# The rank passes' counting products on TensorE, each issued as four products of 32 rows

**Profile.** How to read it: one execution, slowest core, us unless ns; L and a number is a source line. 1 busy time by engine, 2 the same in 40 slices (tenths; PEclk the granted TensorE clock), 3 DMA queues, 4 the chain that set the end, 5 groups by cost and what they waited for, 6 DMA issues and landing times.

```text
span 4644.3 us, 136942 instructions
## 1 busy us (share of the span) xinstructions
PE 4446.2 (96%) x53052; PEld 2196.5 (47%) x53052; DVE 2307.4 (50%) x10628; ACT 1912.3 (41%) x7133; POOL 361.0 (8%) x351
## 2 busy tenths in 40 slices
PE   9888898999999999999999999999999998799999
PEld 7444554444444444444444444344446745555554
DVE  6424313666666666666666666566632524511111
ACT  0010111566666555666666555455531502111111
POOL 0000001000000222000000232013210001000000
PEclk9998899999999999999999999999999999799999
DMA  2000101620000000000000000000003302011111
GB/s 72 25 34 23 49 28 73 189 85 0 9 0 0 1 2 3 3 0 0 0 0 0 2 2 5 0 1 2 1 26 89 77 32 71 30 46 64 55 64 38
DMA packets 49646, 139.42 MB, mean 30 GB/s; under 512 B 25496, under 2 KB 33455, under 8 KB 38171
## 3 DMA queue, kind: packets, MB, share of 16 engines
q1 hardware_dynamic: 39325, 113.73, 7.5%
q0 software_dynamic: 10208, 24.08, 2.6%
HBM read 114.92 MB, written 22.60 MB: 30 GB/s over the span
## 4 chain that ended last, share of the span: by engine, by line
PE 93%; DVE 5%; ACT 1%; issue 1%; POOL 0%; DVEq 0%; ACTq 0%; POOLq 0%
PE PS L1007 48%; PE PS L724 32%; PE PS L1001 4%; PE PS L1063 3%; PE PS L810 2%; PE PS L1141 1%; PE PS L755 1%; PE PS L1191 1%; PE PS L1131 1%; PE PS L1121 1%; ACT BUF L1286 1%; DVE stats L1588 0%; PE PS L783 0%; DVE BUF L1684 0%; POOL BUF L599 0%
## 5 line engine op out<-in xcount | busy, mean ns | idle before, releaser
L1007 PE MATMUL PS<-BUF,ls_hid 128*1 128x256 f32 x40000 | 2310.0, 380 | 4.8 <-DVE ls_hid L2013 4.7
L1007 PEld LDWEIGHTS PS<-BUF,ls_hid 128*1 128x1 f32 x40000 | 927.3, 84 | 1182.4 <-DVE ls_hid L2013 209.8
L1983 DVE STREAM_TRANSPOSE ls_turn<-PS 128x192 f32<-128x192 f32 x1250 | 478.4, 383 | 547.1 <-PE PS L1007 547.0
L1405 ACT ACTIVATE ls_th<-ls_pr 128x1 f32<-128x1 f32 x2500 | 600.8, 287 | 100.9
L724 PE MATMUL PS<-ring,BUF 128*125 128x512 f32 (+1 forms) x1440 | 619.4, 589 | 23.2 <-DVE BUF L1729 5.8
L724 PE MATMUL PS<-BUF,ring 128*128 128x512 f32 (+1 forms) x2176 | 597.2, 436 | 2.3 <-ACT BUF L1286 1.4
L724 PEld LDWEIGHTS PS<-BUF,ring 128*128 128x128 f32 x2176 | 331.7, 192 | 274.3 <-issue 272.3
L2013 DVE SCALAR_TENSOR_TENSOR ls_hid<-ls_gate,ls_th 128x1 f32<-128x1 f32 x2500 | 345.1, 149 | 233.6 <-ACT ls_th L1405 214.4
L724 PEld LDWEIGHTS PS<-ring,BUF 128*125 128x125 f32 x1440 | 270.6, 190 | 353.2 <-issue 333.4
L1398 ACT ACTIVATE ls_gate<-ls_turn 128x6 f32<-128x6 f32 x1250 | 265.5, 212 | 320.4 <-DVE ls_turn L1983 240.7
L1294 ACT ACTIVATE BUF<-PS,cols 128x625 f32<-128x625 f32 x130 | 101.4, 782 | 625.6 <-PE PS L724 622.7
(11 more groups left out here) (312 smaller groups left out, 3092.8 us busy)
## 6 DMA issues: line engine op xcount, KB each, us to landing
cell_bias<-BUF SPq DMA_DIRECT2D x5, 2441.4 KB
BUF<-cell_bias POOLq DMA_DIRECT2D x5, 2441.4 KB, 15.0
ring<-in_L_wo SPq DMA_DIRECT2D x11, 1024.0 KB, 4.9
ring<-in_L_wi SPq DMA_DIRECT2D x8, 1024.0 KB, 4.9
ring<-in_L_wg SPq DMA_DIRECT2D x8, 1024.0 KB, 4.8
ring<-in_L_wout SPq DMA_DIRECT2D x8, 1024.0 KB, 4.8
gate_inputs<-BUF SPq DMA_DIRECT2D x5, 1344.0 KB
BUF<-in_L_wh SPq DMA_DIRECT2D x4, 1024.0 KB, 12.8
```

Source lines behind the costliest of these rows:

```text
L1007: ins = nc.tensor.matmul(ls_sum[u][f][32 * q:32 * q + 1, :].rearrange("p (j n) -> p j n", j=4), ls_hid[:, c:c + 1], ls_half[:, q, c, :, f, :],
L1405: nc.scalar.activation(ls_th[:, f, c:c + 1], ls_pr[:, f, c:c + 1], ACT.Tanh, scale=0.5, bias=ls_pr[:, f, 2 + c:3 + c]).then_inc(ls_tanh[f], 1)
L1983: V.transpose(ls_turn[:, f, 2:8, :], ls_sum[u][f][:, 64:256].rearrange("p (g n) -> p g n", g=6)).then_inc(ls_turned[f], 1)
```

**Timings so far.**

- Median of 3 timed runs: 4644.66 us
- Profiled execution, its own time: 4646.08 us
- Span from first to last instruction: 4644.3 us
- TensorE (PE) busy: 4446.2 us, 96%
- DVE busy: 2307.4 us, 50%
- ACT busy: 1912.3 us, 41%
- GpSimd (POOL) busy: 361.0 us, 8%
- Mean granted TensorE clock: 0.971

**Computes.**

```
gates = x[t] @ Wx + h @ Wh + b        # four gates, 2048 values
c = sigmoid(f) * c + sigmoid(i) * tanh(g)
h = sigmoid(o) * tanh(c)
```

**Modification.**

`rank_add` issues each of its two products as four, for the PSUM rows 0 to 31, 32 to 63, 64 to 95 and 96 to 124, each with the corresponding 32 (the last: 29) columns of the stationary operand and the whole moving operand. The semaphore is raised by the last of the eight. `rank_base`, which starts the table with two products for each column range at the head of a pass, stays as it was.

```
                 def rank_add(m, u):
 
                     for a, b in ((0, 512), (512, N)):
-                        ins = nc.tensor.matmul(PS[0:EP, 1, a:b], m, hot_rank[u][:, a:b], start=False, stop=False,
-                                               skip_group_check=True)
+                        for p in range(0, EP, 32):
+                            e = min(p + 32, EP)
+                            ins = nc.tensor.matmul(PS[p:e, 1, a:b], m[:, p:e], hot_rank[u][:, a:b], start=False, stop=False,
+                                                   skip_group_check=True)
                     return ins
```

**Forecast.** TensorE alone was taken to bound rank steps: 3.675 us plus 0.27 for the tiled product makes 3.945 instead of 4.185, saving 76.8 us over 320 steps, for 4567.9 us; own range 4560 to 4576, 8 in 10 4560 to 4594.

**Outcome.** New time over old: 0.9839, so faster.

| | before | after |
|---|---|---|
| Median of the timed runs | 4644.46 us (4 runs) | 4567.57 us (4 runs, 4565.83 to 4578.24) |
| Ratio | | 0.9839, 95% interval 0.9822 to 0.9856 |
| Profiled execution, its own time | 4646.08 us | 4578.24 us |
| Span | 4644.3 us | 4576.5 us |

The change makes the kernel 76.9 us faster; 4567.9 had been forecast. The profiled execution of the changed kernel is the slowest of its four, so its trace shows 68 us of gain and not 77.

The account below looks back on a forecast made before the run.

Parts of the forecast that it names:

- Step 1: Streaming 512 columns of a rank product as four column tiles side by side: 0.217 us, bounds 0.21 and 0.87.
- Rival C: The four tiles take turns, so a rank product costs 1.07 us and the kernel takes 4824 us; chance 0.04.
- Step 2: Streaming the remaining 113 columns of a rank product in four tiles: 0.05 us, bounds 0.05 and 0.11.
- Rival A: Short sets have a floor of 0.11 us, so the 113-column set costs 0.06 more: 4587 us; chance 0.15.
- Step 3: The two gaps of 0.09 to 0.10 us around the rank product vanish; counted as nothing, bounds 0 and 0.19.
- Rival D: Gaps come from semaphores, or extra ACT and DVE work takes over; only 16 us gained, 4629 us; chance 0.05.
- Step 4: Weight loads of the tiled rank product, 0.11 us for 250 columns, hide beside the set in front: 0 taken.
- rival B: The weight loads come into the open, 0.11 us more a step, giving 4604 us; chance 0.10.
- Step 5: The seeds (L1001) behind the rank product spread slightly more when loads and matmuls mix: 0.005 us.
- the sum: A rank step goes from 4.185 to 3.945 us; 0.24 times 320 steps is 76.8 us saved.
- What is late next: The DVE and ACT chain allows 3.88 us; DVE keeps 0.25 and ACT 0.14 of waiting, so TensorE stays the bound.
- The range: Forecast's own 4560 to 4576 us, partly for 1.2 GHz stretches behind the recurrence; 8 in 10: 4560 to 4594.

Follow-up runs that it names:

- the half change: Against the changed kernel, only the product with tri was tiled and the one with rest left untiled; 4615.55 us, ratio 0.9936 to the kernel before.

**Why the prediction was right, point by point.**

- *What bounds a rank step.* TensorE alone. Doubling the product adds its whole streaming (0.265), and cutting 0.13 from another product takes a step down only to 3.878. Both ends of the balance, 3.945 for TensorE and 3.88 for the chain through DVE and ACT, were read from the trace of before and hold to 2 ns.
- *Step 1, four side by side.* Held: 512 columns take 0.22, not 0.87. Rival C is out.
- *Step 2, the short set.* 0.05: the second product in the doubled kernel costs 0.265 for both sets. With 0.06 more for its short set it would have been 0.32. Rival A is out. With it goes the rule of the Trainium skill ("TensorE: Matmul & The Clock Gate", Part 1, Wait — 56ns, not 53.3ns?) of at least about 25 ns between starts, as far as matmuls of different tiles go: four of them would take 0.10, and the seeds begin 0.05 behind the short set.
- *Step 3, the gaps.* This is where most of the gain comes from. They come back with tiles of 64 and with a single untiled product, and go only when nothing in the step leaves the tiles of 32. Rival D is out.
- *Step 4, the loads.* A load of 32 columns lasts 98 ns against 84 for one column, beside the set in front. Those of L1065 begin at 1262.81, when four L1007 matmuls have just begun. Nothing of them shows in the 0.265 of a product, so rival B is out. That disagrees with the rule of the Trainium skill on which rival B rested ("TensorE: Matmul & The Clock Gate", Part 3, The mechanism), that a load overlaps only where the row group differs: all four tiles here share their rows. The same section of the Trainium skill also lets a load run ahead into the background weight buffer; whether that is what happens here no run shows.
- *Step 5* and *the sum.* 3.944 against 3.945 a step; 76.8 us between the first and the last L1065 against 76.8. That the median of the timed runs also came within 0.4 us of the forecast is in part luck: it rests on three short executions and one long one, and the forecast's trace of before, from which it counts, had the shorter 1227 us behind the recurrence. Had the long ones been the majority, the median would have been near 4577.
- *What is late next.* DVE's 0.25 left was 0.24. ACT's was put at 0.14 and is 0.13 behind `rank_far` (0.16 behind `rank_hot`). One sentence went too far: waits of the loads for `ls_hid` do occur in rank steps now, 25.3 us in 102 (0.25 each), and they were said to prove the prediction wrong. They are waits of the load ahead of its turn; the matmuls follow at 0.217 without a hole.
- *The range* counted on some us behind the recurrence. In the traces they are 9 to 10, a little more than the 8 that the forecast's own range left above its value. In the timed median of the changed kernel they are missing, since six of its nine executions are short ones. They explain why tiles of 64 (step 0.023 shorter, so 7 us) came out equal to before, and why the half change is at 4615 and not 4607: in both traces the stages behind took 1237 us, and every execution of the two has a mean clock of 0.967 or 0.968.

**What to carry to other kernels.**

When narrow tiled products surround one that uses the array otherwise, look at the loads: idle time until "issue" on both sides of it, and a start that comes later than the pitch. Here the two switches and the load they expose cost 0.24 us for 0.27 us of streaming, so tiling the product like its neighbours was worth it though it had four times the instructions and streamed no fewer columns; half a conversion earned 0.023 us a step (another tile width) or nothing (the short product left over). Read the period of a loop and what each engine needs of it, then compare steps and not totals: the stages behind, which run partly at 1.2 GHz, took 1227 to 1237 us for the same instructions, from kernel to kernel and between executions of one. And price a product from its instructions: an f32 one has two.

**What the runs showed of the hardware that was not expected.**

- The order within a row of tiles is not the program's. In the kernel that goes tile by tile the product of 29 columns, the last of the eight and the one that raises the semaphore, ends before one or more of the other tiles' products in 294 of the 320 rank products. By the modelled ends of the records it is done up to 65 ns (27 on average over 320) before the last of the eight, and up to 19 ns (10 on average) in the changed kernel. Nothing reads the table that soon here: DVE's `rank_place` comes over 1 us later. Whoever signals only on the last of several tiled products and reads at once should reckon with it.
- The tiles keep their lag. In the earlier trace rows the four starts of a set lie within 0.01 us. In the changed kernel eight L1001 records take 0.42 us instead of 0.39, because the starts spread over some 0.03 us, and they stay spread through the recurrent sets behind it, whose pitch remains 0.216. The steps are no longer for it (3.944 with the lag, 3.945 forecast without). That a lag costs time only once, where all four have to be done, is an inference and no run tests it.
